# Four-layer graph/attention kernel: the third layer's linear attention projects keys, values and queries as three products of rounded parts

### What is the reference?

```python
xn = _layernorm(x, axis=-1)
x = x + _L2_gnn_ref(xn, ...) + _L2_mix_ref(xn[None], L2_mix_w_qkv, L2_mix_w_proj, L2_mix_b_proj)[0]

def _L2_mix_ref(x, w_qkv, w_proj, b_proj):          # H = 12 heads of D = 64
    qkv = (x @ w_qkv).reshape(b, n, 3, H, D).transpose(2, 0, 3, 1, 4)
    q, k, v = (qkv[0], qkv[1], qkv[2])
    kv = jnp.einsum('bhnd,bhne->bhde', k, v) * SCALE
    gq = jax.nn.gelu(q, approximate=False)
    gkv = jax.nn.gelu(kv, approximate=False)
    out = jnp.einsum('bhtd,bhde->bhte', gq, gkv)
    out = out.transpose(0, 2, 1, 3).reshape(b, n, c)
    return out @ w_proj + b_proj

def _L2_gnn_ref(x, ...):
    h = jax.nn.relu(gat_conv(x, src, dst, W1, att_src1, att_dst1, b1, n))
    return gat_conv(h, src, dst, W2, att_src2, att_dst2, b2, n)
```

### Which lines change?

Keys, values and queries of the third layer's mixer are multiplied as three products of rounded parts. The first two weight panels are loaded, rounded and subtracted in the stage before the second layer's last projection and the third layer's norm (behind `f1` and `pre`); the other four go through the same two pairs of buffers, each when the products that read the pair are done. The normed input is split once more after its transposition. Queries stand behind the states in M's order. The buffers take arena units 8 to 13, so the second convolution's product moves from unit 8 to 14.

```diff
--- before.py
+++ after.py
@@ -2631,7 +2631,9 @@
             rounded = lambda name, n: over.enter_context(nc.sbuf_tensor(name, [P, n], F32R))[:, :]
             rounded("before_unit_1", 2 * D + 6 * COLS + UNIT)
             later_low = rounded("later_input_low", UNIT)
-            rounded("before_unit_14", 12 * UNIT)
+            rounded("before_unit_8", 6 * UNIT)
+            lane_buffers = SplitBuffers([(rounded(f"lane_weight_high{i}", 6 * COLS),
+                                          rounded(f"lane_weight_low{i}", 6 * COLS)) for i in range(2)])
             later_buffers = SplitBuffers([(rounded(f"later_weight_high{i}", 6 * COLS),
                                            rounded(f"later_weight_low{i}", 6 * COLS)) for i in range(2)])
             later_high = rounded("later_input_high", UNIT)
@@ -2998,12 +3000,15 @@
                 return dve.tensor_tensor(X, X, bf2.ap.unsqueeze(1).to_broadcast([P, NT, D]), ALU.add)
 
             pre = Vector(S, add_merged, rows=[bf2], after=[merged.done])
+            kv_parts = PanelParts(S, k, [PANELS["l2_kv"] + i for i in range(2)], lane_buffers,
+                                  after=[f1.done, pre.done]).parts
             down = HalfDown(S, k, PANELS["l1_f2"], f1T, onto(X), after=[f1.done])
             end = down.done
 
         if last_layer >= 2:
 
             t2 = next_norm([end])
+            split_x2 = SplitActivation(S, u(2), later_high, later_low, after=[t2.done])
             G = lane("graph2", (0, 1, 2, 3), (0, 1, 2), (0, 1))
             M = lane("mix2", (4, 5, 6, 7), (3, 4, 5, 6), (2,))
             segments.append((G, M))
@@ -3042,16 +3047,18 @@
             e1 = gat(tok(3), PANELS["l2_gat1"], XNT, "att_s1", "att_d1", [t2.done])
             g1 = AggregateRelu(G, k, tok(3), u(5)[:, 1024:1536].rearrange("p (s n) -> p s n", s=NT), fea(7),
                                "gat_b1", after=[e1.done])
-            e2 = gat(tok(8), PANELS["l2_gat2"], fea(7), "att_s2", "att_d2", [g1.done])
+            e2 = gat(tok(14), PANELS["l2_gat2"], fea(7), "att_s2", "att_d2", [g1.done])
             gb2 = row(G, "gat_b2")
             pre = Vector(G, lambda dve, step: dve.tensor_tensor(
                 X, X, gb2.ap.unsqueeze(1).to_broadcast([P, NT, D]), ALU.add), rows=[gb2], after=[e2.done])
-            g2 = AggregateTokens(G, k, u(5)[:, 1024:1536].rearrange("p (h s n) -> p h s n", h=1, s=NT), 1, tok(8),
+            g2 = AggregateTokens(G, k, u(5)[:, 1024:1536].rearrange("p (h s n) -> p h s n", h=1, s=NT), 1, tok(14),
                                  onto(X), after=[e2.done], drain_after=[pre.done])
 
-            key = LinearTokens(M, k, [(PANELS["l2_kv"], XNT)], 2, copy_half(tok(15)), after=[t2.done])
-            val = LinearTokens(M, k, [(PANELS["l2_kv"] + 2, XNT)], 2, copy_half(tok(16)))
-            q = LinearFeatures(M, k, [(PANELS["l2_q"], XNT)], KC, act_col(k, fea(17), ACT.Gelu), "A")
+            kv_parts = kv_parts + PanelParts(M, k, [PANELS["l2_kv"] + i for i in (2, 3)], lane_buffers).parts
+            key = LinearTokens(M, k, [(PANELS["l2_kv"], later_parts)], 2, copy_half(tok(15)), after=[split_x2.done],
+                               parts=kv_parts[0:2])
+            val = LinearTokens(M, k, [(PANELS["l2_kv"] + 2, later_parts)], 2, copy_half(tok(16)), parts=kv_parts[2:4])
+            q_parts = PanelParts(M, k, [PANELS["l2_q"] + i for i in range(2)], lane_buffers).parts
             gstates = u(18)[:, 0:KC * P].rearrange("p (c e) -> p c e", c=KC)
 
             def keep2(eng, c, ps, step):
@@ -3061,6 +3068,8 @@
 
             kv = KeyValues(M, k, tok(15), tok(16), False, keep2, after=[key.done, val.done])
             kvg = Activation(M, lambda act: act.activation(gstates, gstates, ACT.Gelu), after=[kv.done])
+            q = LinearFeatures(M, k, [(PANELS["l2_q"], later_parts)], KC, act_col(k, fea(17), ACT.Gelu), "A",
+                               parts=q_parts)
             att = QueryStates(M, k, gstates, fea(17), fea(19), after=[kvg.done, q.done])
             pb2 = row(M, "l2_projb")
             mix2 = LinearTokens(M, k, [(PANELS["l2_proj"], fea(19))], 2, plus_row(tok(20), pb2), after=[att.done],
```

### What did one profiled run look like?

One profiled execution on the slowest core, in us unless ns is written; L12 is line 12 of the kernel. 1 busy time (PEld: TensorE's weight loads), 2 busy tenths in 40 slices (PEclk: granted clock), 3 DMA queues, 4 the chain that ended last, 5 costly groups with the idle time before them and its releaser, 6 DMA issues.

```text
span 1673.7 us, 17329 instructions
## 1 busy us (share of the span) xinstructions
PE 1493.9 (89%) x6765; PEld 1097.9 (66%) x6765; DVE 941.2 (56%) x1480; ACT 456.9 (27%) x852; POOL 598.9 (36%) x364
## 2 busy tenths in 40 slices
PE   6998976888999999899999888999999788768997
PEld 3576644665778766689966758555757657536774
DVE  5633979892029999362335641742357655784314
ACT  0003654541037655144300012400212120331113
POOL 0002967870028888079700035200007620000442
PEclk9999988799999999979999599999998898979899
DMA  4324312413344435163313043024333013101400
GB/s 177 143 102 150 104 66 48 166 70 113 121 143 151 132 104 223 71 250 136 146 44 151 1 164 124 6 85 158 144 136 137 29 42 145 73 38 40 189 0 20
DMA packets 30465, 181.75 MB, mean 109 GB/s; under 512 B 4640, under 2 KB 5152, under 8 KB 13736
## 3 DMA queue, kind: packets, MB, share of 16 engines
q1 hardware_dynamic: 30384, 180.64, 30.1%
HBM read 167.25 MB, written 0.79 MB: 100 GB/s over the span
## 4 chain that ended last, share of the span: by engine, by line
PE 48%; issue 24%; DVE 20%; POOL 4%; ACT 2%; DMA 1%; SPq 1%; DVEq 0%; ACTq 0%; POOLq 0%
PE bank L500 12%; PE bank L425 6%; DVE arena L1136 6%; PE bank L341 4%; PE bank L342 4%; PE bank L343 4%; DVE arena L1159 3%; PE bank L548 2%; PE bank L2746 2%; PE bank L1053 2%; POOL later_weight_low L295 2%; PE bank L1909 1%; DVE arena L1142 1%; PE bank L842 1%; PE bank L1706 1%
## 5 line engine op out<-in xcount | busy, mean ns | idle before, releaser
L500 PE MATMUL bank<-panel,arena 128*128 128x384 f32 x1296 | 443.7, 494 | 11.2 <-DVE arena L1217 5.3
L1118 POOL TENSOR_TENSOR arena<-arena 128x1536 f32<-128x1536 f32 (+1 forms) x96 | 321.7, 3371 | 249.6 <-ACT arena L1088 249.0
L500 PEld LDWEIGHTS bank<-panel,arena 128*128 128x128 f32 x1296 | 247.7, 193 | 169.7 <-issue 6.9
L425 PE MATMUL bank<-arena,panel 128*128 128x256 f32 x1116 | 268.2, 386 | 10.9 <-DVE arena L1142 4.2
L1088 ACT ACTIVATE arena<-bank 128x512 f32<-128x512 f32 x384 | 203.6, 602 | 156.4 <-DVE arena L1136 84.5
L425 PEld LDWEIGHTS bank<-arena,panel 128*128 128x128 f32 x1116 | 214.1, 194 | 47.3 <-issue 5.1
L1136 DVE TENSOR_REDUCE arena<-arena 128x32 f32<-128x2048 f32 x96 | 219.4, 2286 | 4.5 <-POOL arena L1118 1.3
L649 POOL TENSOR_TENSOR small_g<-small_g,exponents 128x2 f32<-128x2 f32 (+1 forms) x12 | 15.3, 1275 | 538.8 <-DVE small_g L705 538.7
L1053 PE MATMUL bank<-gate_pairs,gate_stack 128*128 128x512 f32 x384 | 160.3, 507 | 30.6 <-ACT arena L1088 22.6
L295 POOL TENSOR_TENSOR later_weight_low<-panel,later_weight_high 128x384 fp32r<-128x384 f32 x108 | 118.6, 1133 | 52.7 <-ACT later_weight_high L289 52.7
L1053 PEld LDWEIGHTS bank<-gate_pairs,gate_stack 128*128 128x128 f32 x384 | 75.5, 200 | 74.1 <-ACT arena L1088 29.3
(11 more groups left out here) (362 smaller groups left out, 2308.2 us busy)
## 6 DMA issues: line engine op xcount, KB each, us to landing
panel<-in_panels SPq DMA_DIRECT2D x128, 1152.0 KB, 6.9
row_pair<-in_rows SPq DMA_DIRECT2D x15, 384.0 KB, 8.9
row<-in_rows SPq DMA_DIRECT2D x12, 384.0 KB, 6.2
gate_stack<-query_high SPq DMA_DIRECT2D x32, 96.0 KB, 2.2
gate_stack<-query_low SPq DMA_DIRECT2D x32, 96.0 KB, 2.2
gate_stack<-node_high SPq DMA_DIRECT2D x16, 192.0 KB, 2.7
gate_stack<-node_low SPq DMA_DIRECT2D x16, 192.0 KB, 3.2
arena<-in_x SPq DMA_DIRECT2D x2, 768.0 KB, 4.6
```

What stands on the lines that cost most here:

```text
L425: mm = pe.matmul(ps, w[:, c, o * P:(o + 1) * P], x[:, c, :], start=start, stop=stop)
L500: mm = pe.matmul(ps, x[:, c, t * P:(t + 1) * P], w[:, c, :], start=start, stop=stop)
L1118: pool.tensor_tensor(z, z, q, ALU.mult).then_inc(*self.multiplied[i].by)
```

### How long did it take before?

| what | value |
|---|---|
| time, median of 3 runs | 1670.12 us (1666.9 to 1675.19) |
| the profiled execution | 1675.44 us, span 1673.7 us, granted clock 0.938 |
| busy share of the span: PE, DVE, POOL, ACT | 89%, 56%, 36%, 27% |
| chain that ended last, by engine | PE 48%, issue 24%, DVE 20%, POOL 4% |
| third layer's two lanes side by side | 1139.96 to about 1255 us |
| PE busy in 1140 to 1180, 1187 to 1201, 1210 to 1231, 1231 to 1255 us | 40.00, 14.00, 20.88, 20.40 us; granted clock 1.00 in each |
| POOL and ACT busy in 1140 to 1180 us | 0.00 and 0.00 us |
| second graph projection's last copy; last aggregation matmuls | 1231.45; 1249.56 to 1254.99 us |
| rounding a weight panel on ACT (L289) | 2123 ns each |
| a tile of 256 query columns in fp32 | ACT copies (L2600) 2.59 us apart |
| PE idle before the transposes (L578) of two norms, and their 12 records | at 991.49 us: 3.44 us idle, 2.82 us; at 1137.28 us: 1.34 us idle, 1.53 us |

### What did the forecast say?

TensorE was taken to bound the stretch; the graph lane's gain of 8.8 - 5.9 = about 3 us, against 4.5 us lost ahead, summed to about 1.5 us slower: 1671.5 us, range 1664 to 1679.

### Did it help?

Change in run time: +1.1%.

| | before | changed |
|---|---|---|
| median | 1672.62 us (1666.9 to 1675.19) | 1692.28 us (1690.64 to 1694.54) |
| ratio, 95% interval | | 1.0113 (1.0089 to 1.0138) |
| profiled execution, span | 1675.44, 1673.7 us | 1693.09, 1691.3 us |

The change made the kernel 19 to 20 us slower (the ratio gives 18.9 us, the medians of four runs each lie 19.7 us apart). The spans of the two profiled executions lie 17.6 us apart, and 15.0 us of that is in one stretch: from the power in the norm of the second layer's feed-forward part to the power in the norm that follows the third layer's two lanes. It was 1260.01 - 1108.28 = 151.73 us and is 1275.99 - 1109.28 = 166.71 us. Behind the power of the program's last norm nothing differs (127.3 us in both); the other 2.6 us of the spans are 1.0 us ahead of the stretch and 1.6 us between it and that last power, where the program is the same.

A forecast was written before the change was run, and what follows sets the result against it.

The forecast's parts named there:

- TensorE's saving: Third layer's mixer: eight key and value tiles and six query tiles in rounded parts remove 8.8 us of TensorE's work.
- 8.8 - 5.9 = 3 us: Graph lane, end of the stretch: it gains only what the shared TensorE order passes on, about 3 us.
- The wait for the norm's power: Third layer's norm: GpSimd subtracts two panels before the power, so the norm and all behind it wait about 3.5 us.
- The stall for the input's split: After the transposes: the split takes about 4.4 us, three fp32 matmuls cover 1.9 us, TensorE stalls 2.5 us.
- The clock: Transposes of the third layer's norm: TensorE's gap before them grows to about 5 us, so they take about 1 us more.
- A wait of 2.4 us for the fourth panel: After the keys' last product: preparing the panel takes about 8.5 us, the values' first half covers 6.2 us.
- The states' wait for the last value tile: At the states, behind the values: waiting for the last value tile adds about 1 us.

### Why was the prediction wrong?

The main cause, outright: the change takes work from TensorE and gives more to engines that the graph lane's chain needs. GpSimd's subtractions of the six weight panels are the largest part. The stretch from the power in the second layer's last norm to the power behind the third layer's two lanes took 151.73 us before and 166.71 us changed; with one piece of six subtracted it took 157.94 us, 8.8 of the 15.0 us less, and the kernel 1.0032 times the time before in place of 1.0113 (the kernel before, measured anew beside it, took 1677.29 us in place of 1672.62). Of these 8.8 us, 1.5 lie behind the start of the last aggregation, where the length varies for a reason that no run shows; up to there it is 7.3 of 11.9 us. The rest is read from the trace and not isolated: ScalarE's rounding of the query panels ahead of the softmax's exponential (3.8 us late), the input's split (2.8 us) and TensorE at half clock behind the waits, less what TensorE's shorter tiles gave.

The prediction was 1671.5 us, no change, with a range to 1679; measured were 1692.28 us beside 1672.62 us before, 1.13% more (0.89 to 1.38%). Its points:

- TensorE's saving, 8.8 us, from 3.90 to 3.12 us for a token tile and 2.59 to 2.16 us for a feature tile. The rates held: at full clock the passes lie 0.173 and 0.12 us apart. The saving did not come out at the end. Between the powers of the third layer's norms TensorE was busy 118.55 us against 118.59, as its clock fell to half in places, and idle 18.7 us against 6.2.
- **The step that failed**: that the graph lane would gain 8.8 - 5.9 = 3 us inside the stretch, because TensorE sets its pace. Between the powers of the third layer's two norms it lost 12.4 us (137.22 us against 124.79), 0.65 of them in the transposes. TensorE being full was true of the kernel before, but the graph lane was no further ahead than that: its matmuls behind the scores started at 1180.70 us, 0.32 us after VectorE had their input. From the scores on, VectorE and ScalarE set the lane's pace, and the change makes just these two slower. Only the four key tiles stand ahead of the scores, worth 3.1 us; the values' saving falls into the time in which TensorE waits for the scores (3.0 us idle there, none before). With one piece of six subtracted VectorE had its old lengths again, and from the scores to those matmuls it took 8.73 us against 8.89 before: 0.16 us was all that less work on TensorE brought there.
- Left out of the sum: GpSimd's slowing of VectorE. The scores and their diagonal took 1.3 us more and the steps behind the exponential 1.6 us more while GpSimd subtracted. Two rows of the trace of before show it, the same last step of a norm beside GpSimd's subtractions and without them:

```profile
988.83 2.61 DVE L709 TENSOR_SCALAR arena<-arena,small_g 128x768 f32<-128x768 f32 x2 [0.81 <-POOL small_g L649]
...
1109.02 1.27 DVE L709 TENSOR_SCALAR arena<-arena,small_g 128x768 f32<-128x768 f32 x2 [0.81 <-POOL small_g L649]
```

- Left out of the sum: ScalarE's order. The rounding of the second query panel waits for the values' last product, and the exponential stands behind it. With the queries in fp32 again, ahead of the states, the exponential came at once and the stretch took 160.51 us, 6.2 us less. With the roundings moved behind the exponential, the exponential started 3.8 us earlier and the stretch was 1.6 us longer, since TensorE then stood 8.5 us before the queries: it is the work of preparing the panels that lies on the path, not its place in ScalarE's order alone. With queries alone in rounded parts the stretch took 157.41 us.
- The wait for the norm's power, forecast 3.5 us: right in kind, 2.55 us in size, as the twelve subtractions took 11.49 us and not 12 to 13.6. Putting the first two panels behind the power gained 0.2 us at the first product, because the norm's last step and the split then ran beside them.
- The stall for the input's split, forecast 2.5 us: 2.80 us. Two errors cancel: the split took 2.8 us and not 4.4, since VectorE needs 0.92 us for a half when GpSimd is idle (1.75 us in the row used, beside its subtractions), and no fp32 matmuls of the other lane stood ahead of the keys.
- The clock, forecast 1 us, at the transposes only: mis-sized. The transposes and their copies took 0.65 us more, the first 18 passes 2.7 us more (5.8 us at half clock), and behind a wait of 6.0 us the granted clock was 0.50 again from 1201 to 1207 us. With warming matmuls in the first two gaps the scores started 3.2 us earlier, but only 1.1 us of that was left at the last aggregation; the stretch took 164.25 us, 2.5 us less.
- A wait of 2.4 us for the fourth panel: did not occur. The panel was ready at 1183.59 us, 9.8 us after the keys' last product and so later than the 8.5 us forecast, but 3.6 us of the graph lane's fp32 matmuls ran in that time beside the values' first half, and the forecast had not counted these.
- The states' wait for the last value tile, forecast 1 us: 0.7 us. A second wait was left out: TensorE then stood 6.0 us before the last states' products, for VectorE's copies of the earlier ones, which come behind the softmax's last step in VectorE's order.
- The last aggregation and what follows it took 3.06 us more, 13.51 against 10.45 us, with the same instructions: its 16 records took 8.47 us against 5.43 with the granted clock down to half. TensorE's wait just ahead was 2.9 us in both. Six variants of the change took 11.85 to 12.91 us, so each has 1.4 us or more of this too, and no run tells why the kernel before was spared; this part stays open.

GpSimd's hold on VectorE is a rule of the Trainium skill as well, in "SBUF — State Buffer", section "Who interferes with whom": VectorE's instructions with two inputs in SBUF contend with GpSimd's reads, its 2-port modes, which `tensor_scalar` can enter, contend with GpSimd, and `tensor_reduce` on trn2 never does. The trace agrees for three kinds of instruction beside the subtractions: the scores' two-input product of 128x1536 went from 1.76 to 2.34 and 2.62 us and the softmax's last `tensor_scalar` pair from 0.61 to 2.00 us, while the scores' reduction stayed at 1.75 us.

### What carries over to other kernels?

When work is moved off the busiest engine, ask piece by piece how long the lane that sets the end really waits for it. Here the tiles ahead of the scores could be passed on, but between the scores and the matmuls behind them the lane waited 0.3 us for TensorE, so the values' saving found nothing to shorten; and 9 us of TensorE's work were paid for with roundings on ScalarE and subtractions on GpSimd that stood in that lane's way. Count what prepares an operand (rounding, subtracting, the buffers' waits) in each engine's fixed order, next to the instruction of the other lane that stands behind it. And price an instruction of VectorE by a row in which GpSimd does what it will do in the new kernel.

### What did the runs show of the hardware?

- VectorE's instructions slow down by kind while GpSimd subtracts: a two-input subtraction of 128x768 with rounded output takes 0.92 us beside an idle GpSimd and 1.75 us beside a busy one (in the second layer's split), a pair of `tensor_scalar` of 128x768 1.27 and 2.61 us, the product of 128x1536 1.76 and up to 2.62 us, the reduction of 128x1536 1.75 us in both.
- Behind gaps of 3.9 us before the transposes and 3.3 us before the first product TensorE ran at half clock (passes 0.32 us apart, granted clock 0.50 from 1140 to 1152 us); with the gaps before the transposes and before this product filled by warming matmuls the granted clock was 1.00 from 1140 to 1179 us and passes were 0.17 us apart.
- After the same wait of 2.9 us ahead of the last transposes the clock fell in the changed kernel (16 records in 8.47 us) and not in the kernel before (5.43 us).
